# Four buffers for values and indices in a scatter of edge rows, with masks and additions ahead of the numbering

**Profile.** The page is one execution under the profiler, slowest core; times in us unless marked ns, Lnnn a source line. Parts: engine busy times, 40 slices in busy tenths (PEclk is TensorE's granted clock), DMA queues, the critical chain, the costliest instruction groups (busy, mean ns, idle before and its releaser), DMA issues. The chain is left out here.

```text
span 5474.2 us, 101109 instructions
## 1 busy us (share of the span) xinstructions
PE 2516.8 (46%) x20890; PEld 2382.3 (44%) x20890; DVE 3088.5 (56%) x11821; ACT 2030.1 (37%) x6266; POOL 3173.7 (58%) x3164
## 2 busy tenths in 40 slices
PE   2555555555555555431333223233333434556666
PEld 2445555555555555331233223233333434555555
DVE  4785555567777777566775444443244443334445
ACT  1128898875555656653222111111111111111101
POOL 0456666677777777711777554555655556666602
PEclk9777777777777777555555666667667667778868
DMA  4444443444444443113555555556434334555533
GB/s 137 116 124 113 106 103 107 108 116 120 119 119 123 119 120 106 52 49 101 169 179 185 172 176 166 191 165 192 150 110 120 109 114 145 152 161 148 153 103 106
DMA packets 436895, 714.90 MB, mean 131 GB/s; under 512 B 76309, under 2 KB 196241, under 8 KB 436460
## 3 DMA queue, kind: packets, MB, share of 16 engines
q1 hardware_dynamic: 258506, 344.38, 22.5%
q0 software_dynamic: 100480, 208.40, 13.5%
q10 hardware_dynamic: 77522, 157.79, 8.4%
HBM read 432.19 MB, written 280.48 MB: 130 GB/s over the span
## 5 line engine op out<-in xcount | busy, mean ns | idle before, releaser
L1748 POOL DMA_INDIRECT slots<-val,idx x1568 | 1596.6, 1018 | 1045.5 <-ACT val L1710 594.6
L836 POOL DMA_INDIRECT gath<-h_table,stage x1568 | 1517.8, 968 | 609.3 <-issue 452.1
L1710 ACT ACTIVATE val<-ps_val,w_lo 128x128 f32<-128x128 f32 x1568 | 431.8, 379 | 2240.4 <-PE ps_val L1672 2142.2
L1682 PE MATMUL ps_red<-back,hi_src 128*128 128x130 f32 x2108 | 447.3, 395 | 1168.6 <-DVE hi_src L1597 1115.5
L1682 PEld LDWEIGHTS ps_red<-back,hi_src 128*128 128x128 f32 x2108 | 416.0, 300 | 1194.3 <-issue 1193.9
L1231 PE MATMUL ps_w<-spread,gath 128*128 128x128 f32 x3136 | 617.8, 378 | 431.6 <-ACT spread L1153 400.5
L1231 PEld LDWEIGHTS ps_w<-spread,gath 128*128 128x128 f32 x3136 | 577.7, 285 | 453.5 <-issue 451.9
L1217 PE MATMUL ps_pick<-tab,onehot 128*128 128x98 bf16 x9408 | 585.9, 230 | 351.3 <-DVE picked L881 322.6
L1217 PEld LDWEIGHTS ps_pick<-tab,onehot 128*128 128x128 bf16 x9408 | 546.1, 111 | 384.9 <-issue 378.7
L1672 PE MATMUL ps_val<-win,pick 128*128 128x128 f32 x3136 | 478.6, 317 | 398.9 <-DVE pick L1581 341.4
L1672 PEld LDWEIGHTS ps_val<-win,pick 128*128 128x128 f32 x3136 | 455.2, 231 | 414.4 <-issue 411.5
(11 more groups left out here) (276 smaller groups left out, 2778.0 us busy)
## 6 DMA issues: line engine op xcount, KB each, us to landing
slots<-zero_rows ACTq DMA_DIRECT2D x33, 2096.0 KB, 9.4
lo_rows<-lo_src_flat SPq DMA_DIRECT2D x196, 256.0 KB
lo_rows<-lo_dst_flat SPq DMA_DIRECT2D x196, 256.0 KB
drow<-dst_flat SPq DMA_DIRECT2D x196, 256.0 KB
slots<-zero_rows ACTq DMA_DIRECT2D x30, 1310.0 KB
back<-slots SPq DMA_DIRECT2D x100, 393.0 KB, 5.6
back<-slots SPq DMA_DIRECT2D x98, 327.5 KB, 4.3
back<-slots SPq DMA_DIRECT2D x100, 262.0 KB, 8.9
```

Of the source, the lines that this page charges most:

```text
L836: pool.indirect_dma_start(gath[:, s, j, :], None, h_table, bass.IndirectOffsetOnAxis(ap=stage[s][:, j:j + 1], axis=0)).then_inc(s_gath[s], 16)
L1682: mm = pe.matmul(ps_red[b][:, 0:RS], own[b][:, a, :], back[b][:, a, 0:RS], start=(a == 0), stop=(a == CAPS[r] - 1))
L1710: cp = act.activation(val[:, slot, 0:D], ps_val[q][h][:, j, :], ACT.Copy, scale=w_lo[:, bass.ds((first + i * 2) * GT + h * HG + j, 1), 0])
L1748: pool.indirect_dma_start(slots[p], bass.IndirectOffsetOnAxis(ap=idx[q][:, tile:tile + 1], axis=0), val[:, q * GT + tile, :], None).then_i ...
```

**Starting point.**

- median of 3 runs: 5492.38 us (5485.44 to 5499.7)
- profiled execution, its own time: 5476.04 us
- its span in the profile: 5474.2 us
- busy in the span: GpSimd (POOL), VectorE (DVE), TensorE (PE), ScalarE (ACT): 3173.7, 3088.5, 2516.8, 2030.1 us
- second layer's indirect scatters (line 1748): first start to last start: 2587.8 to 5218.6 us, 1568 issues

**Reference program.**

```python
h = jnp.maximum(_layernorm(x), 0.0)
x = x + gat(h, src, dst)            # softmax by dst, sum of alpha * h[src] by dst
h = jnp.maximum(_layernorm(x), 0.0)
msg = edge_weight[:, None] * (concat(h[src], h[dst]) @ weight)
sums = segment_sum(msg, src);  counts = segment_sum(ones, src)
x = x + sums / maximum(counts, 1)[:, None] + bias
```

**Patch.**

`val`, `idx` and the scatter's semaphores get four buffers in place of two (`QV`); an iteration of `SEGMENTS` takes four groups in place of two; within each group's part of an iteration, masks and additions of the blocks read back stand ahead of the numbering. Round sizes are made multiples of four, and the numbering is divided over iterations anew. In the first layer counting is spread over seven chunks in place of five, and the last 28 of round 0's 98 bins are numbered in the last two chunks. Two `settle` calls and some fills move from the start of the second layer to the end of the first; `settle` rounds the window number itself. `sums` is cleared by ScalarE and GpSimd, `own_b` lies in `src_i`.

```diff
-SCAT = (40, 60, 50, 28, 18)
+SCAT = (40, 60, 48, 28, 20)
+QV = 4
-SEGMENTS = ((0, 0, 17, 0, 0, 0), (0, 0, 3, 0, 0, 17),
-            (1, 0, 25, 4, 0, 0), (1, 0, 5, 0, 100, 25),
-            (2, 1, 20, 4, 0, 0), (2, 1, 5, 4, 80, 20),
-            (3, 2, 14, 7, 0, 0), (4, 3, 9, 11, 0, 0), (5, 4, 14, 7, 0, 0))
+SEGMENTS = ((0, 0, 9, 0, 0, 0, ((1, 11),)), (0, 0, 1, 0, 0, 9, ()),
+            (1, 0, 14, 7, 0, 0, ((2, 7),)), (1, 0, 1, 0, 0, 14, ()),
+            (2, 1, 11, 9, 0, 0, ((3, 9),)), (2, 1, 1, 0, 0, 11, ()),
+            (3, 2, 7, 14, 0, 0, ()), (4, 3, 5, 20, 0, 0, ()), (5, 4, 7, 14, 0, 0, ()))
-RANK_IN = {0: ((1, 6),), 1: ((2, 4),), 2: ((3, 5),), 3: (), 4: (), 5: ()}
-SLOTS = [32 * 13, 32 * 20, 20 * 30, 12 * 30, 8 * 30]
+SLOTS = [32 * 13, 64 * 10, 36 * 15, 20 * 15, 16 * 15]
-COUNT_CHUNKS = 5
-COUNT_AT = [2 if s < 6 else 1 for s in range(CT // GT)]
+COUNT_CHUNKS = 7
+COUNT_AT = [2 if s < 1 else 1 for s in range(CT // GT)]
...
-                chunk(add=NCH - 2, norm=NCH - 1, between=last_table(0))
-                chunk(add=NCH - 1, between=last_table(1))
+                chunk(add=NCH - 2, norm=NCH - 1, between=last_ranks(0))
+                chunk(add=NCH - 1, between=last_ranks(1))
+                settle(dve, 0, RANKED0)
+                settle(dve, NR - 1, RANKED0 + SETTLE)
...
-        val = sb(st, "val", [P, 2 * GT, RW])
-        idx = [sb(st, f"idx{q}", [P, GT], I32) for q in range(2)]
-        slot_f = [sb(st, f"slot_f{q}", [P, GT]) for q in range(2)]
+        val = sb(st, "val", [P, QV * GT, RW])
+        idx = [sb(st, f"idx{q}", [P, GT], I32) for q in range(QV)]
+        slot_f = [sb(st, f"slot_f{q}", [P, GT]) for q in range(QV)]
...
-        s_scat = [[sem(f"scattered{q}{h}") for h in range(2)] for q in range(2)]
+        s_scat = [sem(f"scattered{q}") for q in range(QV)]
...
-                dve.memset(sums[:], 0.0)
...
-                    for h in range(2):
-                        hold(dve, s_scat[q][h], (first // 2 + i) * (16 * HG) + 16)
+                    hold(dve, s_scat[v], i * (16 * GT) + (first // QV * (16 * GT) + 16))
...
                         def step(i, last=False):
-                            for q in range(2):
-                                if p < NR and not (last and q):
-                                    group_masks(turn, SA[p] + 2 * first_it + q + 1, i)
+                            for q in range(QV):
+                                if p < NR and not (last and q == QV - 1):
+                                    group_masks(turn, SA[p] + QV * first_it + q + 1, i)
+                                for n in parts(per, QV)[q]:
+                                    own_masks(turn, seg, i, n)
+                                    if n > 1:
+                                        add_block(turn, seg, i, n - 2)
                                 for e, (r1, many) in enumerate(ranks):
-                                    for m in halves(many)[q]:
+                                    for m in parts(many, QV)[q]:
                                         rank_bin(dve, r1, i * many + m, s_rank,
...
-                                for n in halves(per)[q]:
-                                    own_masks(turn, seg, i, n)
-                                    if n > 1:
-                                        add_block(turn, seg, i, n - 2)
```

More of the change, by code:

```diff
@@ L56, with parts @@
 NSG = sum(SCAT)
+QV = 4
 RING1 = 4
 UNIT = 4
-SEGMENTS = ((0, 0, 17, 0, 0, 0), (0, 0, 3, 0, 0, 17),
[3 rows of a table removed]
+SEGMENTS = ((0, 0, 9, 0, 0, 0, ((1, 11),)), (0, 0, 1, 0, 0, 9, ()),
[3 rows of a table added]
 LAST_SCATTER = 7
-RANK_IN = {0: ((1, 6),), 1: ((2, 4),), 2: ((3, 5),), 3: (), 4: (), 5: ()}
-BLANK_IN = {0: ((1, 32),), 1: ((2, 20), (3, 12), (4, 8)), 2: (), 3: (), 4: ()}
+BLANK_IN = (((1, (16, 16, 16, 16)),), ((2, (12, 12, 12, 0)), (3, (8, 8, 4, 0)), (4, (4, 4, 4, 4))), (), (), ())
 BLANK_L0 = 32
-SLOTS = [32 * 13, 32 * 20, 20 * 30, 12 * 30, 8 * 30]
+SLOTS = [32 * 13, 64 * 10, 36 * 15, 20 * 15, 16 * 15]
 TRASH = max(SLOTS) * P
-ZEROED = 16 * (SCAT[0] // 2 + 3 * (SCAT[1] // 2))
+ZEROED = 16 * (4 * 10 + 10 * 15)
 PADT = E // P
 MAGIC = 1.5 * 2.0 ** 23
-COUNT_CHUNKS = 5
-COUNT_AT = [2 if s < 6 else 1 for s in range(CT // GT)]
+COUNT_CHUNKS = 7
+COUNT_AT = [2 if s < 1 else 1 for s in range(CT // GT)]
 BINS = sum(COUNT_AT) * COUNT_CHUNKS
+SETTLE = 10
 RANKED0 = 6 * NB
[L76 to L81, removed]
+RANKED1 = RANKED0 + 2 * SETTLE
+RANKED = 3 * (9 * 11 + 14 * 7 + 11 * 9) + 3 * SETTLE
+def parts(n, of):
+    return [range(n * q // of, n * (q + 1) // of) for q in range(of)]
 BIG = 1e30
@@ L722, in settle @@
                 lambda: dve.tensor_scalar(its_round, its_round, -MAGIC, None, ALU.add),
-                lambda: dve.scalar_tensor_tensor(hi_dst[:, lo:hi], its_round, passes_col[:], neg_dl[:, lo:hi],
-                                                 ALU.mult, ALU.add),
+                lambda: dve.tensor_scalar(far, neg_dl[:, lo:hi], -1.0 / W, 0.5 / W - 0.5, ALU.mult, ALU.add),
+                lambda: dve.tensor_scalar(far, far, MAGIC, None, ALU.add),
+                lambda: dve.tensor_scalar(far, far, -MAGIC, None, ALU.add),
+                lambda: dve.scalar_tensor_tensor(far, its_round, passes_col[:], far, ALU.mult, ALU.add),
                 lambda: dve.scalar_tensor_tensor(here, its_round, -cap, here, ALU.mult, ALU.add),
@@ L729, in settle, with blank @@
                 hold(dve, s_rank, at + (n + 1))
-        def blank(eng, r, i, each, semaphore):
-            eng.dma_start(slots[r][bass.ds(i * (each * P), each * P), :].rearrange(
+        def blank(eng, r, at, each, semaphore):
+            eng.dma_start(slots[r][bass.ds(at * P, each * P), :].rearrange(
                 "(p u a) c -> p u (a c)", p=P, a=UNIT),
@@ L1109, in _, with last_ranks @@
                           between=lambda s: rank_bin(dve, 0, c * CG + s, s_rank, (c * CG + s) * 3))
-                def last_table(half):
+                def last_ranks(half):
                     def some(s):
-                        for n in range(s * 7 // 2, (s + 1) * 7 // 2):
-                            n += half * NB // 2
-                            rank_bin(dve, NR - 1, n, s_rank, (NB + n) * 3)
-                    return some
-                chunk(add=NCH - 2, norm=NCH - 1, between=last_table(0))
-                chunk(add=NCH - 1, between=last_table(1))
+                        n = (NCH - 2 - COUNT_CHUNKS + half) * CG + s
+                        done = half * (NB // 2)
+                        rank_bin(dve, 0, n, s_rank, (n + (done + s * 7 // 2)) * 3)
+                        for m in range(s * 7 // 2, (s + 1) * 7 // 2):
+                            rank_bin(dve, NR - 1, done + m, s_rank, (n + 1 + done + m) * 3)
+                    return some
+                chunk(add=NCH - 2, norm=NCH - 1, between=last_ranks(0))
+                chunk(add=NCH - 1, between=last_ranks(1))
+                settle(dve, 0, RANKED0)
+                settle(dve, NR - 1, RANKED0 + SETTLE)
+                first(dve.memset(hi_dst[E % P:P, PADT:PADT + 1], 0.0))
+                dve.memset(hi_dst[:, PADT + 1:T], 0.0)
+                dve.memset(place_f[E % P:P, PADT:PADT + 1], float(P))
+                for t in range(PADT + 1, T):
+                    dve.memset(place_f[:, t:t + 1], float(P * (t - PADT + 1)))
             @block.scalar
@@ L1414, in build @@
         HG = GT // 2
+        key = hi_dst
         sums = sb(agg_stack, "sums", [P, NB + 2, RS])
-        far, far_i, key = neg_dl, src_i, hi_dst
         base_now = sb(st, "base_now1", [1, NG], I32)
@@ L1464, in blanked @@
             def blanked(p):
-                return 16 * sum(SCAT[n] // 2 * len(BLANK_IN[n]) for n in range(p))
+                return 16 * sum(SCAT[n] // QV * sum(e > 0 for _, each in BLANK_IN[n] for e in each) for n in range(p))
             def scattered(eng, groups):
-                for q in range(2):
-                    for h in range(2):
-                        hold(eng, s_scat[q][h], groups // 2 * (16 * HG) + 16)
+                for q in range(QV):
+                    hold(eng, s_scat[q], groups // QV * (16 * GT) + 16)
             def ring(per, n):
-                return 2 if (per, n) == (5, 4) else n % RING1
+                return 2 if (per, n) == (9, 8) else n % RING1
             order = [(seg, n) for seg, x in enumerate(SEGMENTS) for _ in range(x[2]) for n in range(x[3])]
@@ L1506, in group_in @@
                 def group_in(turn, first, i):
-                    n = turn * (NSG // 2) + first // 2 + i
+                    n = turn * (NSG // 2) + i * 2 + first // 2
                     q = first % 2
-                    at = first + i * 2
+                    at = first + i * QV
                     base = sp.value_load(base_now[0:1, bass.ds(at, 1)], min_val=0, max_val=NP)
@@ L1516, in rows_back @@
                 def rows_back(turn, seg, i, n):
-                    _, r, _, per, first_bin, _ = SEGMENTS[seg]
+                    _, r, _, per, first_bin, _, _ = SEGMENTS[seg]
```

(85 more changed lines are left out.)

12 lines of the change are left out of this document (6 added, 6 removed).

**Estimate beforehand.** The prediction took GpSimd's scatter issues as the second layer's pace, with a removable wait behind two buffers. Its sum was 5492 - 420 - 20 + 10 = 5062 us, range 4940 to 5230 us.

**Effect.** Change in run time: -9.7%.

The changed kernel takes 4964.06 us (median of 4 runs, 4959.49 to 4967.41) against 5496.04 us for the kernel before in the same comparison: a ratio of 0.9033 (95% interval 0.9015 to 0.9051), 532 us less. The profiled executions differ by 516.5 us of span, 5474.2 against 4957.7 us.

A forecast was written before the change was run, and what follows sets the result against it.

The forecast's parts named there:

- The bound of the stretch: Second layer's scatters: GpSimd's issues set the pace, about 10.7 us per group of eight; the 594.6 us wait for values is extra.
- Room on VectorE: Second layer, four buffers: VectorE's work per four groups, about 30 us before waits in the second phase, fits into some 43 us.
- The first round would gain little: Second layer's first phase: eleven numberings per four groups leave VectorE less room, so little is gained there; no size given.
- The 420 us: Second layer's scatters: about 420 of GpSimd's 595 us wait goes; phase boundaries, read-back and denser DMA keep the rest.
- Start and first layer: Clearing sums and settling leave the second layer's start, 20 us less; 28 numberings moved into the first layer, 10 us more.
- The other side: Second layer: VectorE's work itself, not the buffers, feeds GpSimd's wait; nothing won, about 5550 us; chance 0.03 for slower.

**Why the prediction was right, and which term was mis-sized.**

**Main cause.** GpSimd waited 594.6 us for values, because VectorE's wait for a landed scatter and its numbering both stood ahead of the masks that TensorE's queue needed before the next product. Either cure works without the other: four buffers with the old order left 78.0 us of the wait, the new order with two buffers 348.4 us. Their gains overlap. With the old order, going from two to four buffers took the kernel from 0.9965 to 0.9176 of the time before, about 431 us; with the new order it took it from 0.9566 to 0.9033, about 291 us. The order was worth about 218 us with two buffers and about 78 us with four (46 us by the two kernels' times as they stand, the kernel before having been 32 us faster beside the one with the old order). The rest of the edit, longer iterations and an even spread of the numbering among them, was worth about 19 us together.

**The bound of the stretch.** The prediction said that GpSimd's issues set the pace and that its wait behind ScalarE's copies could go. That was right: the wait went from 594.6 to 38.4 us, and the second and third of the five rounds came down from 14.74 and 14.30 to 10.73 and 10.77 us per group of eight issues, about the 10.7 us that it had read from the first round as the pace of free issues.

**Room on VectorE.** It held that about 30 us of VectorE's work per four groups fit into 43 us. That was right: with a scan of 1.48 us added to each of the 196 groups, 291 us in all, the changed kernel's wait for values was 41.4 us in place of 38.4. The scans were not free all the same: the kernel took about 141 us longer, since GpSimd's issues themselves took 119.3 us longer, a cost that the prediction did not have.

**The first round would gain little.** The forecast was right, the reason was not. The prediction gave VectorE's lesser room there, with eleven numberings per four groups. But there was nothing to gain: GpSimd waited only 14.9 us for values in that round before the change. The round went from 10.86 to 11.19 us a group, 13.4 us longer in all, as its issues took 350.2 us in place of 332.4.

**The 420 us.** This term was mis-sized. The prediction let 420 of 595 us go and left 175 us to phase boundaries, read-back and denser DMA; the scatter stretch shrank by 488.8 us. Only 38.4 us of the wait stayed; what was lost besides were 36.2 us of longer issues and 34.8 us of idle time without a wait, most of it gaps of 0.30 us that the waits had covered. The step that failed is that it gave the wait to the buffers alone and put no price on the order, though it named it. The 420 us are close to what the buffers bring with the old order, 431 us; the further 78 us of the order are about the 69 us that this term fell short. That both come so near is luck in part: the 420 us were a judgement, not a sum of priced steps. The picture behind it, that VectorE's work and GpSimd's issues alternate, was too simple as well: the same scans cost the kernel before only 154 us, of which 45.9 us were wait and 89.7 us longer issues. What held up GpSimd was when the masks for TensorE's next job came, behind a landed scatter and the numbering, and not VectorE's total of work: in the kernel before, GpSimd's pauses of over 1 us for values add up to 590.0 us, and in those that make up 463.1 us TensorE's longest wait was for these masks.

**Start and first layer.** 20 us less at the start of the second layer were forecast, 21.8 us measured; 10 us more in the first layer, 3.5 us measured. The 9.4 us won behind the last scatter were not in the sum. With the 68.8 us of the largest term these make up the 86.5 us by which the profiles' 516.5 us exceed the 430 us of the sum.

**The other side.** The kernel would have ended slower if VectorE's work itself had fed the wait. Against it stands that the wait went although VectorE's busy time hardly changed over the execution (3088.5 us before, 3061.4 us after). But the place of that work did feed part of the wait: with the masks moved ahead of the numbering and still two buffers it fell from 594.6 to 348.4 us.

**What to carry to other kernels.**

When an engine idles for a product, follow the chain to the engine that works in program order, and see what stands ahead of that product in its queue: here block sums held up the next group's product, and moving their masks forward was worth about 218 us with the two buffers that were there. Buffers and order can remove the same wait, so the price of one depends on whether the other is in: price both, apart and together. Idle time of an engine is room only for work that may stand anywhere; work ahead of a mask that another queue needs can be paid though the engine idles later.

**What the runs showed of the hardware.**

VectorE's work lengthens GpSimd's scatter issues, even when no semaphore joins them. Adding 196 scans of 640 columns raised the mean issue from 1041 to 1117 ns in the changed kernel (119.3 us in all, about 0.6 us for each scan of 1.48 us) and from 1018 to 1075 ns in the kernel before. The issues that no VectorE operation overlapped kept their length: 0.97 us on the mean with the scans (298 issues) and without (362 issues, none over 0.98 us). In the kernel before there were 562 such issues, so the change itself, with VectorE working beside more of them, has longer issues too. The timeline of the change at the start of the second layer shows single cases:

```profile
2574.77 0.97 POOL L1752 DMA_INDIRECT slots<-val,idx  x1 [0.30 <-issue]
...
2575.34 1.22 DVE L707 TENSOR_TENSOR_SCAN running<-member,first_at 128x480 f32<-128x480 int16 x1 [0.22 <-DVE member L704]
2576.05 1.28 POOL L1752 DMA_INDIRECT slots<-val,idx  x1 [0.30 <-issue]
...
2577.63 0.97 POOL L1752 DMA_INDIRECT slots<-val,idx  x1 [0.30 <-issue]
...
2578.21 1.22 DVE L707 TENSOR_TENSOR_SCAN running<-member,first_at 128x480 f32<-128x480 int16 x1 [0.22 <-DVE member L704]
...
2578.91 1.30 POOL L1752 DMA_INDIRECT slots<-val,idx  x1 [0.30 <-issue]
```

The two issues that start inside a scan take 1.28 and 1.30 us and end 0.77 and 0.78 us after the scan's end; the two that start outside take 0.97 us. The Trainium skill ("SBUF — State Buffer", section "Who interferes with whom") states that a VectorE instruction with two SBUF inputs contends with a GpSimd instruction that reads SBUF; these lines agree, as both inputs of the scan lie in SBUF. Two inputs are not the only case here: in the kernel before, 104 issues that started inside the making of `pick`, which compares one wide tile with a column, took 1.12 us on the mean and up to 1.47 us, with no scan, mask or copy of numbers beside them. No run here tells which of the issue's steps was held. It matters for the next step on this kernel: with the waits gone, GpSimd's issues are the pace, and VectorE's work is paid through them.
